# Second cross attention: a signal for each chunk of the rotated queries, and the exponentials of a unit behind the next unit's query halves

## What was changed

TensorE signals `e_big` after each of the four chunks, in place of once after the fourth. VectorE's rotation waits for the chunk that its next operation reads. ScalarE makes the exponentials of unit u-2 after the high halves of unit u's queries, ahead of the copy of the scores; before, it made them at the end of unit u-1. One exponential is added behind the loop, since the last units' are now made there.

```diff
             def big(hp, b, a):
...
                     last = mm3(pe, banks[:, c, :], weights(hp % 2, 0, first, P), weights(hp % 2, 1, first, P),
                                eq_hi[:, a, :], eq_lo[:, a, :], True, True)
-                last.then_inc(e_big, 1)
+                    last.then_inc(e_big, 1)
...
                 query(u, 0)
                 query(u, 1)
+                if later[2]:
+                    exps(u - 2)
                 if later[1]:
                     scores(u - 1)
                 act.wait_ge(e_gp, u + 1)
...
                 if later[2]:
                     high(*ago(hp, b, 2))
                 scalar_item(act, hp + 1, b)
-                if later[1]:
-                    exps(u - 1)
...
             last_unit = PAIRS * B - 1
+            exps(last_unit - 1)
             scores(last_unit)
             high(PAIRS - 1, B - 2)
             exps(last_unit)
...
             def rotate(u, a):
                 n = 2 * u + a
-                vec.wait_ge(e_big, n + 1)
                 if not isinstance(u, int) or u:
                     vec.wait_ge(e_s, u)
                 for c in range(QC):
+                    if c < 2:
+                        vec.wait_ge(e_big, 4 * n + 2 * c + 1)
                     nc.vector.tensor_tensor(e_p[:, a, c, :], banks[:, c, :], e_cos[:, c, :], ALU.mult).then_inc(e_rot, 1)
                     if above(n, 1):
                         if c < QC - 1:
                             vec.wait_ge(e_pd, (QC - 1) * (n - 1) + c + 1)
                         else:
                             vec.wait_ge(e_rot, ROT * n)
+                    if c < 2:
+                        vec.wait_ge(e_big, 4 * n + 2 * c + 2)
                     nc.vector.tensor_tensor(e_t2[:, c, :], banks[:, QC - c, :], e_sin[:, QC - 1 - c, :], ALU.mult)\
                         .then_inc(e_rot, 1)
```

## What the kernel has to compute

```python
def _L1_xattn_ref(hidden_q, kv_c, Wq, w_kc_q, w_kc_kv, W_qr, W_kr, Wo):
    DIM_Q, H, K, D_C, D_CQ, R = (512, 16, 128, 128, 384, 64)
    ...
    q_hk = (hidden_q @ Wq.T).reshape(Bv, Sv, H, K)
    q_big = jnp.einsum('bshk,hkq->bshq', q_hk, w_kc_q)
    q_big = _apply_rope(q_big, sin_q[None, :, None, :], cos_q[None, :, None, :])
    kv_r = _apply_rope(kv_c, sin_k[None], cos_k[None])
    q_r = jnp.einsum('bshq,hqr->bhsr', q_big, W_qr)
    k_r = jnp.einsum('bld,hdr->bhlr', kv_r, W_kr)
    scores = jnp.einsum('bhsr,bhlr->bhsl', q_r, k_r)
    attn = jax.nn.softmax(scores, axis=-1)
    ctx_c = jnp.einsum('bhsl,bld->bhsd', attn, kv_r)
    ctx_lat = jnp.einsum('bhsd,hkd->bhsk', ctx_c, w_kc_kv)
    ctx = ctx_lat.transpose(0, 2, 1, 3).reshape(Bv, Sv, H * K)
    return ctx @ Wo.T
```

## Baseline

| | value |
|---|---|
| time, median of 3 | 2300.53 us |
| profiled execution: time, span | 2301.99 us, 2300.2 us |
| TensorE (PE) busy | 1889.3 us, 82% |
| VectorE (DVE) busy | 1466.4 us, 64% |
| ScalarE (ACT) busy | 771.6 us, 34% |
| GpSimd (POOL) busy | 609.3 us, 26% |

### Its profile

The page is one execution under the profiler, slowest core; times in us unless marked ns, Lnnn a source line. Parts: engine busy times, 40 slices in busy tenths (PEclk is TensorE's granted clock), DMA queues, the critical chain, the costliest instruction groups (busy, mean ns, idle before and its releaser), DMA issues.

```text
span 2300.2 us, 31611 instructions
## 1 busy us (share of the span) xinstructions
PE 1889.3 (82%) x10980; PEld 936.8 (41%) x10980; DVE 1466.4 (64%) x2349; ACT 771.6 (34%) x1187; POOL 609.3 (26%) x419
## 2 busy tenths in 40 slices
PE   7998676589899997899985988888988678659980
PEld 3443343244344443555552334334433234435540
DVE  4558767778864435666666788888888753453327
ACT  3334345533223323454452222222222231324432
POOL 3200000029990022322210233233222100234433
PEclk9998888889999997999998999999999889769995
DMA  7312012213540000000010000000000111523325
GB/s 267 110 73 79 1 37 73 73 66 113 178 151 1 1 3 19 21 19 18 20 59 15 27 18 23 17 17 23 17 19 21 45 55 51 192 65 110 115 89 191
DMA packets 51589, 143.28 MB, mean 62 GB/s; under 512 B 8031, under 2 KB 15071, under 8 KB 47264
## 3 DMA queue, kind: packets, MB, share of 16 engines
q1 hardware_dynamic: 45248, 123.28, 15.5%
q0 software_dynamic: 6240, 18.62, 2.6%
HBM read 106.22 MB, written 31.20 MB: 60 GB/s over the span
## 4 chain that ended last, share of the span: by engine, by line
PE 46%; issue 26%; DVE 15%; POOL 6%; ACT 4%; DMA 2%; DVEq 0%; POOLq 0%; SPq 0%; ACTq 0%
PE banks L119 8%; PE banks L121 8%; PE banks L120 8%; POOL e_p L1743 5%; PE banks L951 3%; PE banks L949 3%; PE banks L1399 3%; PE banks L961 2%; PE banks L963 2%; DVE ch_lo L1039 1%; DVE bn_raw L140 1%; DVE resid L151 1%; PE banks L1365 1%; PE banks L1294 1%; DVE d_nmax L1545 1%
## 5 line engine op out<-in xcount | busy, mean ns | idle before, releaser
L1743 POOL TENSOR_TENSOR e_p<-e_p,e_t 128x512 f32<-128x512 f32 x128 | 159.9, 1271 | 431.2 <-DVE e_t L1987 431.2
L949 PE MATMUL banks<-xT_hi,wc 128*128 128x512 f16 x512 | 194.1, 379 | 2.9 <-DVE c_hid L1034 1.9
L951 PE MATMUL banks<-xT_lo,wc 128*128 128x512 f16 x512 | 194.0, 379 | 0.0
L1981 DVE TENSOR_TENSOR e_p<-banks,e_cos 128x512 f32<-128x512 f32 x192 | 130.9, 682 | 47.1 <-PE banks L121 46.9
L119 PE MATMUL banks<-eq_hi,ew_hi 128*128 128x512 f16 x256 | 97.9, 383 | 45.1 <-DVE e_t L1987 45.1
L1987 DVE TENSOR_TENSOR e_t<-banks,e_sin 128x512 f32<-128x512 f32 x192 | 130.6, 680 | 0.0
L1545 DVE TENSOR_REDUCE d_nmax<-banks 128x1 f32<-128x384 f32 (+1 forms) x192 | 88.0, 504 | 46.7 <-PE banks L1367 46.4
L1902 ACT ACTIVATE e_sm<-e_sm 128x512 f32<-128x512 f32 x32 | 20.1, 630 | 284.3 <-DVE e_sm L2007 284.3
L1039 DVE TENSOR_TENSOR ch_lo<-c_hid,ch_hi 128x512 f16<-128x512 f32 x64 | 85.6, 1338 | 43.8 <-ACT ch_hi L1005 43.8
L505 POOL TENSOR_SCALAR raw<-raw 128x2048 f32<-128x2048 f32 (+2 forms) x8 | 26.8, 3349 | 319.3 <-DMA raw<-wd 281.3
L1034 DVE SCALAR_TENSOR_TENSOR c_hid<-banks,tern,c_silu 128x512 f32<-128x512 f32 x64 | 47.8, 747 | 97.1 <-PE banks L951 93.6
(11 more groups left out here) (381 smaller groups left out, 4985.3 us busy)
## 6 DMA issues: line engine op xcount, KB each, us to landing
raw<-wc SPq DMA_DIRECT2D x24, 1024.0 KB, 4.8
e_raw<-we SPq DMA_DIRECT2D x48, 320.0 KB, 2.9
p_raw<-wf SPq DMA_DIRECT2D x16, 768.0 KB, 5.6
wsplit<-p_cut SPq DMA_DIRECT2D x16, 768.0 KB, 4.0
f_w<-wsplit SPq DMA_DIRECT2D x16, 768.0 KB, 6.3
f_back<-ybuf SPq DMA_DIRECT2D x8, 1024.0 KB, 12.9
xT_raw<-xT SPq DMA_DIRECT2D x4, 1024.0 KB, 16.5
wa_raw<-wa SPq DMA_DIRECT2D x4, 1024.0 KB, 10.4
```

The source lines that it names most:

```text
L949: nc.tensor.matmul(banks[:, w, :], wc[:, KC * w + k, bass.ts(e, P)], xT_hi[:, k, bass.ts(b, S)], start=k == 0, stop=False)
L951: last = nc.tensor.matmul(banks[:, w, :], wc[:, KC * w + k, bass.ts(e, P)], xT_lo[:, k, bass.ts(b, S)], start=False, stop=k == KC - 1)
L1743: nc.gpsimd.tensor_tensor(e_p[:, a, c, :], e_p[:, a, c, :], e_t2[:, c, :], ALU.add)\
L1981: nc.vector.tensor_tensor(e_p[:, a, c, :], banks[:, c, :], e_cos[:, c, :], ALU.mult).then_inc(e_rot, 1)
```

## A guess before measuring

TensorE was taken to bound the stage, with idle time that comes from VectorE. Waits of 44 us (rotation) and 10 us (kr_lo) sum to 54 us; 47 us taken off 2300.5 us gave 2253 us, range 2238 to 2272.

## Timing with the edit

The edit saved 2.9% of the run time.

The changed kernel takes 2232.52 us (median of 4 runs, 2230.51 to 2235.34), the kernel before 2301.14 us (median of 4 too): the ratio is 0.9709, with a 95% interval of 0.9683 to 0.9735, or 68.6 us less. The forecast was 2253 us (2238 to 2272): the right side, and too little, since the measured time lies 5.5 us under the range.

The account below looks back on a forecast made before the run.

Parts of the forecast that it names:

- 54 us of waits: Second cross attention, 32 units: the sum of 44 us before chunk matmuls and 10 us before score matmuls waiting for kr_lo.
- the 7 us held back: VectorE then runs at 14.0 us in a unit of about 15, so some waits stay: 47 us taken off, not 54.
- what a wait of TensorE costs: Waits priced by TensorE's listed idle time: 1.4 us a unit for the rotation, 2.25 us a head pair for kr_lo.
- the rotation start some 1.9 us earlier: First part: with a signal per chunk, VectorE's rotation may start some 0.9 us after the first chunk, unless VectorE is busy.
- most of 44 us: First part: TensorE's waits for the rotation to free banks, 32 units at 1.4 us, would mostly go.
- 10 us for kr_lo: Second part: the exponential behind the queries frees kr_hi at once, saving 1.3 us of 2.25 for 8 head pairs.
- the busy time of 14.8 us a unit: In the window read, TensorE is busy 413.3 us of 470, 14.8 us a unit, so it bounds the stage.
- 28 units in the 470 us: Window read of the second cross attention: 28 units take 470 us, 16.8 us each.
- the two parts: First, chunk signals start the rotation earlier, 44 us; second, exponentials behind the queries shorten the kr_lo wait, 10 us.
- The strongest way to slower: Exponential before the copy of the scores delays each unit 0.63 us, rotation no earlier: 2321 us; chance of slower 0.03.

## Looking back

### Why the prediction was on the right side, and too small

The forecast took 54 us of waits, held 7 us of them back, and came to 2253 us, with a range from 2238; the kernel took 2232.5 us. Two steps of that sum failed: the 7 us held back, and what a wait of TensorE costs, which was 10.6 us too low. With both put right the same sum gives 2300.5 - 54 - 10.6 = 2236 us.

**The main cause.** The kernel went from 2301.1 to 2232.5 us because TensorE, which sets the pace of the 32 units of this stage, stopped waiting. Its idle time before the chunk matmuls, until the rotation had freed their banks, fell from 45.1 to 1.1 us over the whole run, and its wait for kr_lo before the score matmuls from 15.8 to 5.5 us. That is 54.3 us. The stage, from its first query half to its last score matmul, fell from 1816.8 - 1269.7 = 547.1 us to 1749.0 - 1267.2 = 481.8 us, or 65.3 us; the rest of the kernel kept its time within some 3 us.

**Right: what ended the waits.** The prediction had the rotation start some 1.9 us earlier with a signal per chunk, which is more than the 1.4 us a unit that TensorE waited, so that most of 44 us would go: 44.0 us went. In the changed kernel the rotation starts 0.86 us after the first chunk, where it started 2.80 us after it before:

```profile
1419.05 0.39 PE L119 MATMUL banks<-eq_hi,ew_hi 128*128 128x512 f16 x1
...
1419.91 0.69 DVE L1983 TENSOR_TENSOR e_p<-banks,e_cos 128x512 f32<-128x512 f32 x1 [0.29 <-PE banks L121]
```

It is the first head's rotation that matters. With the second head's rotation put back behind all four of its chunks, the kernel took 2235.9 us, with the same waits. The prediction also counted 10 us for kr_lo, and 15.8 - 5.5 = 10.3 us went; with the exponentials' new place alone the kernel was 12.2 us faster.

**Wrong: 7 us held back because VectorE is busy 14.0 us of a unit of about 15.** None of it stayed: 54.3 us of listed idle time went, against 54 us counted. With the chunk signals and the new place of the exponentials an ordinary unit takes 14.57 us on TensorE, which has no listed idle time in it. Leaving out an operation of 0.68 us a unit of VectorE's work left that at 14.58 us, so VectorE, though busy 382.8 of 400 us, doesn't hold TensorE up there. That run was 7 us faster than the changed kernel all the same. In its trace the stage is 4.5 us shorter, 3.5 us of it in six units that begin a head pair (16.24 to about 15.65 us); the rest of the 7 us isn't placed.

**Mis-sized: what a wait of TensorE costs.** The prediction priced waits by the listed idle time, and took the busy time of 14.8 us a unit for TensorE's need. Both were off, in the same way. (It also counted 28 units in the 470 us of the window, where four units take 68.4 us, so 27.5: a unit held 15.0 us of TensorE's busy time and 14.3 us of VectorE's.) In a stream the 128 x 512 matmuls start 0.215 us apart but are listed 0.38 us long, since one overlaps the next; when TensorE stops, the last one's remaining 0.165 us is busy time in which nothing starts. An ordinary unit lost 1.36 us of listed idle time, and two such ends (0.33 us; the first follows four transposes, listed 0.61 us where the next matmul can start after 0.44): 1.69 us of the 1.71 us by which it became shorter. Over 32 units two ends make 32 x 0.33 = 10.6 us, which with 54.3 us gives 64.9 of the stage's 65.3 us. TensorE's busy time in the stage shows the same 10.5 us, before and after, with as many matmuls:

```profile
core 0: us, PE busy (x) PEld busy (x) DVE busy (x) ACT busy (x) POOL busy (x), PEclk, DMA share, GB/s
1269.69:1817.43 547.74, 479.51 (x2461) 213.73 (x2459) 452.74 (x743) 129.37 (x235) 159.92 (x128) 0.99 0.07 19
1267.23:1749.55 482.32, 469.04 (x2461) 217.04 (x2459) 453.84 (x743) 132.95 (x235) 161.50 (x128) 0.99 0.08 22
```

With the exponentials moved alone, where TensorE still stops twice a unit, it stays at 479.5 us. (Over the whole run it fell by 13.7 us; the other 3 us lie outside the stage.)

The Trainium skill says the same of the mechanism: by its page "TensorE: Matmul & The Clock Gate", section "Step-by-step: what each phase is for", the drain of one matmul overlaps the fill of the next, and a lone matmul can't hide its drain. This trace agrees, with 0.215 us from start to start against 0.38 us listed. The Trainium skill's page "Perfetto Trace Analysis", section "Identifying the Most-Contended Engine", says that matmul busy time is not a good measure of how close a kernel is to the limit, because pipelined instructions look smaller in the trace. That it misleads holds here too: 10.5 us of the stage's busy time belonged to the waits.

**Missed: the two parts need each other.** The prediction added the parts and gave the exponential's place only the kr_lo wait. Signals alone made the kernel 34.6 us faster, the exponentials alone 12.2 us, both together 66.9 us in the same measure: some 20 us belong to neither alone. In the four traces the stage took 547.1 us before, 514.8 with the signals alone, 536.9 with the exponentials alone and 481.8 with both, which makes it 22.8 us.

With the old place and the signals, ScalarE made the exponential at 1419.66 us, after VectorE's centring, and the query halves at 1420.19 us; VectorE waited 1.2 us for them in each ordinary unit, and its round came to 15.34 us, longer than TensorE's 14.57 us. Before the change the same wait cost nothing in those units, since TensorE was held up elsewhere for longer: with the exponentials moved alone an ordinary unit took 16.28 us as before (two score matmuls at 1413.34 and 1429.62 us).

The unit lengths of the four traces place the 22.8 us, over seven head pairs. With the signals alone two ordinary units of each pair took 15.24 and 15.35 us in place of 14.57 us: 7 x 1.45 = 10 us. The unit that begins a pair took 19.50 us before, 18.57 with the signals, 18.05 with the exponentials and 16.24 with both, so 0.88 us come only with both: 6 us. And with the signals alone the granted clock fell for a few us in four of the seven pairs, where the next unit took 16.2 us in place of 14.57 us: some 6.6 us.

**Open.** Why the clock fell in four of those pairs and not in the other three is not shown.

**The strongest way to slower** was that the exponential, now between the query halves and the copy of the scores, would delay every unit by its 0.63 us. It didn't: it runs at 1416.93 us, while the score matmuls that the copy waits for run from 1416.33 us for 2.79 us.

### What to carry to other kernels

When an engine's idle time is to be removed, price each wait by the distance from start to start of its instructions, with and without the wait; the listed idle time leaves out the end of the last pipelined instruction. Before holding back a part of a gain because a second engine is nearly full, look at what that engine does around the loop: here VectorE at 96% cost nothing in ordinary units and about 0.6 us in those that begin a head pair, while a cheap operation in the wrong place of ScalarE's list, ahead of halves that were ready to be made, cost some 30 us (2263.0 against 2232.5 us). Two waits that hide each other are worth testing one by one and together.

### What the runs showed of the hardware

The granted clock was 1.00 before and after the change in every 20 us stretch from 1340 to 1740 us, though before the change TensorE waited 2.25 us ahead of the first score matmuls of each head pair there. With the signals alone, a wait of about that length came in stretches where TensorE was busy 0.65 and 1.09 of 2 us, and the granted clock then read 0.84, 0.50 (the 1.2 GHz level) and 0.81 in three stretches of 2 us before it was back at 2.4 GHz. The score matmuls in those stretches took 4.49 us in place of 2.80 us. It happened in four of seven head pairs, and why a wait that was harmless before lowered the clock here is not settled by these runs.
